# A graph network's first layer: who casts the edge counts to fp32r

## The chip, the cores and the metric

The kernel runs on one core of one Trainium2 chip. Its engines are TensorE (PE, matmuls, with its weight loads shown apart as PEld), VectorE (DVE), ScalarE (ACT), GpSimd (POOL) and SyncE (SP, which here only issues DMAs). The metric is the device time of one execution in microseconds (us), lower is better; each version is given as the median of its runs.

## The reference, cut to what matters

6250 nodes with 128 features and 200000 edges, sorted by destination. A layer norm and a relu, two graph convolutions (`gcn_conv`), and a second block with an edge network follow one another. The change is in the first `gcn_conv`:

```python
def gcn_conv(x, edge_index, W, b):
    src = concat([edge_index[0], loop]);  dst = concat([edge_index[1], loop])
    deg = segment_sum(ones_like(dst), dst, num_segments=n)
    dinv = where(deg > 0, rsqrt(maximum(deg, 1.0)), 0.0)
    norm = dinv[src] * dinv[dst]
    h = x @ W
    msg = h[src] * norm[:, None]
    out = segment_sum(msg, dst, num_segments=n)
    return out + b

h = relu(gcn_conv(x, edge_index, W1, b1))
h = relu(gcn_conv(h, edge_index, W2, b2))
```

The segment sum is the same as a product with the matrix of edge counts: how many edges go from source s to destination d.

## The kernel before

The 6250 nodes are 49 blocks of 128 (the last one partly filled). Destinations are worked on in 13 groups of four blocks, 512 columns (`NG`, `G`, `GC`; the last group has one block), sources in seven chunks of seven blocks (`NCH`, `CH`). A pair of group and chunk is one turn of the loop, 91 in all, of which 84 have four destination blocks (nj = 4) and 7 have one.

The edges of each pair of blocks lie in slots, one per partition (`tab`). `first_layer` builds the count matrix and uses it at once; the second layer reads it back from HBM. For one chunk:

- VectorE spreads the slot numbers (`ids`, L1065) into `ids2`, and compares them with a row of numbers, `iotaN`, which gives one-hot matrices in bf16 (`hot`, L1075; L1084 where nj = 1). Two instructions per chunk: 4096 columns for the first four source blocks (`oh4`) and 3072 for the other three (`oh3`). Both inputs are in SBUF. Each of the two one-hot areas exists once.
- TensorE multiplies source and destination one-hots (`count`, L1166), 128 columns each, in four parts (`PART`: two, two, two and one source blocks) into two PSUM tiles `pA` that take turns.
- ScalarE evicts each part to `blk` in bf16 (L1235), two buffers by the chunk's parity. The blocks 4 to 6 it also casts straight from PSUM to `cnt3` in fp32r (L1240). SP writes `blk` to HBM for the second layer (L1255).
- The blocks 0 to 3 are cast from `blk` to `cnt4` in fp32r, 2048 columns, by VectorE (`cast`, L1096). VectorE does this one chunk late: chunk n's cast stands behind the compares of chunk n + 1.
- TensorE adds the products of the node table `gr` (in two parts, high and low) with the counts into `pO` (`add`, L1176), 512 columns each, one chunk late as well: six adds for `cnt3`, and four and four for `cnt4`, between the counting parts of the next chunk.
- Once per group VectorE scales the group's own rows (`scaled`, L1100) and the finished sum (`scale_sum`, L1106, from PSUM), TensorE adds the own product (L1153), and ScalarE applies bias and relu (L1226).

The order on each engine is written out by hand, and semaphores tie the engines: `b_ev` counts ScalarE's evictions (four per chunk), `b_ex` its casts, `b_cast` the casts to `cnt4`, `b_agg4` the adds that have read it, `b_mm` the counting parts. TensorE waits for `b_cast` behind its third counting part. ScalarE waits for the cast of the chunk two before, ahead of writing the same `blk`.

GpSimd makes constants at the start (L187 to L215) and works in the last stage of the kernel: there, per group, two tensor_tensor of 512 f32 columns (L1765, L1770) prepare a base that VectorE adds in four scalar_tensor_tensor of 128 columns (L1753, both tensors in SBUF), after a tensor_tensor from PSUM (L1747).

Of the kernel before, what the change touches and what calls it, by code (L numbers as in the profile page):

```python
# [21 lines left out]
P = 128  # L22
# [3 lines left out]
G = 4  # L26
NG = -(-NB // G)
NBP = NG * G
GC = G * P
CH = 7  # L30
NCH = NB // CH
# [13 lines left out]
def gnn(nc, x, src, dst, W1, b1, W2, b2, Wn, bn, We, be, Wl, bl, out):  # L45
    f32, bf16, i32 = mybir.dt.float32, mybir.dt.bfloat16, mybir.dt.int32
    f32r = mybir.dt.float32r
# [16 lines left out]
    with ctx:  # L64
        def sb(name, shape, dt, c=ctx):
            return c.enter_context(nc.sbuf_tensor(name, shape, dt))
# [7 lines left out]
        def wait(eng, s, value):  # L74

            if not isinstance(value, int) or value > 0:
                eng.wait_ge(s, value)  # L77
# [21 lines left out]
        ctl = sb("ctl", [1, 64], i32)  # L99
        FLAG = 60  # L100
# [917 lines left out]
        def first_layer(W, bias):  # L1018
            cb = ExitStack()
            with cb:  # L1020
# [4 lines left out]
                blk = [area[:, NA + NO + i * CH * GC:NA + NO + (i + 1) * CH * GC].rearrange(  # L1025
                    "p (i n) -> p i n", n=GC) for i in range(2)]
                gT = area[:, :].bitcast(f32)[:, 0:NBP * P]
                ids2 = [sb(f"b_ids{i}", [P, CH, 2 * G, 2], bf16, cb) for i in range(2)]
                cnt4 = sb("b_cnt4", [P, G, GC], f32r, cb)
                cnt3 = sb("b_cnt3", [P, CH - G, GC], f32r, cb)  # L1030
                hs = [sb(f"b_hs{i}", [P, GC], f32, cb) for i in range(2)]
                sc = [sb(f"b_sc{i}", [P, GC], f32, cb) for i in range(2)]
# [4 lines left out]
                NPT = len(PART)  # L1037
# [16 lines left out]
                def before(g, c, nj):  # L1054
                    if c:
                        return g, c - 1, nj
                    return g - 1, NCH - 1, G

                with nc.Block() as block:
                    @block.vector  # L1060
                    def _(dve):
                        flag = dve.value_load(ctl[0:1, FLAG:FLAG + 1], min_val=0, max_val=1)
# [26 lines left out]
                                        ALU.is_equal)  # L1089
                                last.then_inc(made, 1)  # L1090

                        def cast(g, c, p, nj):
                            n = g * NCH + c
                            dve.wait_ge(b_ev, n * NPT + 2)
                            wait(dve, b_agg4, n)
                            nc.vector.tensor_copy(cnt4[:, :, 0:nj * P], blk[p][:, 0:G, 0:nj * P]).then_inc(b_cast, 1)  # L1096

                        def scaled(g, q, nj):
                            wait(dve, b_own, g - 1)
                            nc.vector.tensor_tensor(hs[q][:, 0:nj * P], hT[:, ds(g * GC, nj * P)],  # L1100
                                                    dinvT[:, ds(g * GC, nj * P)], ALU.mult).then_inc(b_hs, 1)

                        def scale_sum(g, q, nj):
                            dve.wait_ge(b_own, g + 1)
                            wait(dve, b_out, g - 1)
                            nc.vector.tensor_tensor(sc[q][:, 0:nj * P], pO[q][:, 0:nj * P],  # L1106
                                                    dinvT[:, ds(g * GC, nj * P)], ALU.mult).then_inc(b_sc, 1)

                        def chunk(g, q, c, p, nj, first):
                            if c == 0:  # L1110
                                scaled(g, q, nj)
                            if c == 2 and not (isinstance(g, int) and g == 0):
                                scale_sum(g - 1, 1 - q, G)
                            ids(g, c, p, nj)
                            dve.wait_ge(b_ids, g * NCH + c + 1)
                            hot(g, c, p, nj, 0, b_oh4)
                            hot(g, c, p, nj, 1, b_oh3)
                            if not first:
                                cast(*before(g, c, nj)[:2], 1 - p, before(g, c, nj)[2])
                        with dve.If(flag > 0):  # L1120
                            each(dve, chunk)
                            cast(NG - 1, NCH - 1, (NCH - 1) % 2, 1)
                            scale_sum(NG - 1, 0, 1)
                        with dve.Else():
                            with dve.Fori(0, NG) as g:
# [21 lines left out]
                    @block.tensor  # L1147
                    def _(pe):
                        flag = pe.value_load(ctl[0:1, FLAG:FLAG + 1], min_val=0, max_val=1)

                        def own(q, nj, start):

                            return nc.tensor.matmul(pO[q][:, 0:nj * P], W[:, :], hs[q][:, 0:nj * P],  # L1153
                                                    start=start, stop=True, skip_group_check=True)

                        def count(g, c, t, nj):
                            n = g * NCH + c
                            i0, w = PART[t]
                            u = i0 // G
                            pe.wait_ge((b_oh4, b_oh3)[u], n + 1)  # L1160
                            wait(pe, b_ev, n * NPT + t - 1)
                            if t < 2:
                                wait(pe, b_ex, n * 2 - 1 + t)
                            for i in range(w):
                                for j in range(nj):
                                    last = nc.tensor.matmul(pA[t % 2][:, i, j * P:(j + 1) * P],  # L1166
                                                            ohe[u][:, i0 - u * G + i, 2 * j, :],
                                                            ohe[u][:, i0 - u * G + i, 2 * j + 1, :],
                                                            start=True, stop=True)
                            last.then_inc(b_mm, 1)  # L1170

                        def add(g, q, c, nj, i0, i1):
                            t = cnt4 if i0 < G else cnt3
                            for i in range(i0, i1):
                                for part in range(2):
                                    last = nc.tensor.matmul(  # L1176
                                        pO[q][:, 0:nj * P], gr[:, c * CH + i, part, :], t[:, i % G, 0:nj * P],
                                        start=c == 0 and i == G and part == 0, stop=False, skip_group_check=True)
                            return last

                        def chunk(g, q, c, p, nj, first):
                            if first:
                                count(g, c, 0, nj)
                                count(g, c, 1, nj)
                                count(g, c, 2, nj)
                                count(g, c, 3, nj)
                                return
                            gb, cb_, njb = before(g, c, nj)
                            qb = q if c else 1 - q
                            nb = gb * NCH + cb_  # L1190
                            count(g, c, 0, nj)
                            count(g, c, 1, nj)
                            if cb_ == 0:
                                wait(pe, b_sc, gb - 1)
                            pe.wait_ge(b_ex, nb * 2 + 2)
                            add(gb, qb, cb_, njb, G, CH).then_inc(b_agg3, 1)
                            count(g, c, 2, nj)
                            pe.wait_ge(b_cast, nb + 1)
                            add(gb, qb, cb_, njb, 0, 2)
                            count(g, c, 3, nj)  # L1200
                            add(gb, qb, cb_, njb, 2, G).then_inc(b_agg4, 1)
                            if c == 0:
                                pe.wait_ge(b_hs, gb + 1)
                                own(qb, njb, False).then_inc(b_own, 1)

                        with pe.If(flag > 0):
                            each(pe, chunk)
                            nb = NG * NCH - 1
                            pe.wait_ge(b_ex, nb * 2 + 2)
                            add(NG - 1, 0, NCH - 1, 1, G, CH).then_inc(b_agg3, 1)  # L1210
                            pe.wait_ge(b_cast, nb + 1)
                            add(NG - 1, 0, NCH - 1, 1, 0, G).then_inc(b_agg4, 1)
                            pe.wait_ge(b_hs, NG)
                            own(0, 1, False).then_inc(b_own, 1)
                        with pe.Else():
                            with pe.Fori(0, NG) as g:
                                pe.wait_ge(b_hs, g + 1)
                                own(0, G, True).then_inc(b_self, 1)

                    @block.scalar  # L1220
                    def _(act):
# [39 lines left out]

        table_block("t1", W1s)
        first_layer(W1s, b1c)
        table_block("t2", W2s)
        gcn_block("g2", W2s, b2c)
# [546 lines left out]
```

## Time and profile before

| | |
|---|---|
| median of 3 runs | 3036.55 us (3033.74 to 3036.67) |
| profiled execution, its own time | 3035.97 us |
| its span, first to last instruction | 3034.1 us |
| mean granted TensorE clock | 0.943 |
| `first_layer` in the span | from about 557 to 1059 us |

The profile is one execution, recorded by instruction. Times in it are from the span's start. "Busy" is the time in which an engine had at least one instruction running; instructions of one engine overlap a little, so the distance from one start to the next is what a step takes up. Idle time is put down to the semaphore that came last.

### The profile page before, as it was taken

What the parts mean: (1) busy time and instruction counts of PE and PEld (TensorE: products, weight loads), DVE (VectorE), ACT (ScalarE), POOL (GpSimd) and SP (SyncE); (2) the same over time, 40 slices, a digit from 0 to 9 for tenths busy, and PEclk for the clock granted to TensorE, in tenths of its full rate; (3) what the DMA queues carried; (4) which work ended last, traced back from release to release, by engine and by line L of the source; (5) the groups of instructions that cost most, each with busy time, mean ns of one, the idle gap of its engine ahead of it and who ended that gap; (6) DMA issues with size and microseconds to landing.
All of it is one profiled execution on the core that took longest, in us unless ns stands there. A gap on an engine that the chain in (4) does not pass through costs nothing. (4 is left out here: it accounts for less than half of the span.)

```text
span 3034.1 us, 79903 instructions
## 1 busy us (share of the span) xinstructions
PE 2727.6 (90%) x30272; PEld 2274.3 (75%) x30272; DVE 2575.6 (85%) x2853; ACT 1630.6 (54%) x2721; POOL 39.6 (1%) x50
## 2 busy tenths in 40 slices
PE   5777775799999989996879999999999999999995
PEld 3666663666666768884558888888888888888885
DVE  8999996899999866666339999999999999999997
ACT  1111111688888710002337777777777777777773
POOL 1000000000000000000000000000000000000003
PEclk8888885899999999997879999999999999999999
DMA  2000000243443468880124444444444444445443
GB/s 73 3 3 3 3 3 1 86 170 159 163 163 158 142 207 278 277 261 16 49 100 114 116 111 113 113 112 114 112 112 114 111 113 113 111 114 112 112 103 133
DMA packets 170408, 339.06 MB, mean 112 GB/s; under 512 B 34786, under 2 KB 133226, under 8 KB 170346
## 3 DMA queue, kind: packets, MB, share of 16 engines
q1 hardware_dynamic: 168474, 337.63, 38.2%
q8 instruction: 40, 0.66, 0.1%
q10 hardware_dynamic: 1872, 0.59, 0.1%
q14 instruction: 22, 0.18, 0.0%
HBM read 248.24 MB, written 89.92 MB: 111 GB/s over the span
## 5 line engine op out<-in xcount | busy, mean ns | idle before, releaser
L1579 PE MATMUL pD<-nega,pick 128*128 128x128 bf16 x7203 | 798.0, 220 | 9.4 <-DVE pick L1492 9.4
L1582 PE MATMUL pD<-gp,pick 128*128 128x128 bf16 x7203 | 794.9, 219 | 0.0
L1595 PE MATMUL pAg<-msg,put 128*128 128x512 f32 x2401 | 643.4, 407 | 2.4 <-DVE msg L1513 2.4
L1579 PEld LDWEIGHTS pD<-nega,pick 128*128 128x128 bf16 x7203 | 494.1, 98 | 90.7 <-issue 80.3
L1643 ACT ACTIVATE msg<-pD 128x896 fp32r<-128x896 f32 x343 | 315.7, 920 | 373.7 <-PE pD L1582 373.7
L1582 PEld LDWEIGHTS pD<-gp,pick 128*128 128x128 bf16 x7203 | 503.9, 98 | 0.0
L1595 PEld LDWEIGHTS pAg<-msg,put 128*128 128x128 f32 x2401 | 426.2, 189 | 79.7 <-issue 3.0
L1509 DVE TENSOR_TENSOR msg<-pD,msg 128x896 fp32r<-128x896 f32 x343 | 374.4, 1092 | 120.1 <-ACT msg L1643 118.3
L1500 DVE TENSOR_TENSOR put<-iotaF,slotA 128x896 fp32r<-128x896 f32 x343 | 371.5, 1083 | 0.0
L1513 DVE SCALAR_TENSOR_TENSOR msg<-pD,msg 128x896 fp32r<-128x896 f32 x343 | 370.5, 1080 | 0.0
L1235 ACT ACTIVATE b_area<-b_pA 128x1024 bf16<-128x1024 f32 (+1 forms) x364 | 310.8, 884 | 81.5 <-PE b_pA L1166 79.3
L1176 PE MATMUL b_pO<-b_cnt,gr 128*128 128x512 f32 (+1 forms) x1274 | 350.7, 404 | 0.1
L1075 DVE TENSOR_TENSOR b_area<-iotaN,b_ids 128x4096 bf16<-128x4096 bf16 (+1 forms) x168 | 335.5, 2023 | 15.3 <-PE b_pA L1166 3.4
L1647 ACT ACTIVATE msg<-msg 128x896 fp32r<-128x896 f32 x343 | 326.8, 953 | 10.9
L1654 ACT ACTIVATE seen<-pick 128x896 bf16<-128x896 bf16 x343 | 320.0, 933 | 0.0
L940 PE MATMUL g_p<-g_cnt,gr 128*128 128x512 f32 (+1 forms) x1274 | 286.6, 386 | 7.4 <-DVE g_cnt L977 7.4
L940 PEld LDWEIGHTS g_p<-g_cnt,gr 128*128 128x128 f32 x1274 | 232.9, 189 | 59.3 <-DVE g_cnt L977 7.6
L977 DVE CAST g_cnt<-g_ring 128x2048 fp32r<-128x2048 bf16 (+3 forms) x182 | 183.5, 1039 | 96.9 <-PE g_p L940 93.6
L1492 DVE TENSOR_SCALAR pick<-pick,idCol 128x1792 bf16<-128x1792 bf16 x343 | 232.0, 676 | 15.3 <-DMA pick<-slot_rows 15.3
L1176 PEld LDWEIGHTS b_pO<-b_cnt,gr 128*128 128x128 f32 x1274 | 216.0, 191 | 30.4 <-ACT b_cnt L1240 0.3
L1166 PEld LDWEIGHTS b_pA<-b_area 128*128 128x128 bf16 x2401 | 139.2, 98 | 124.8 <-issue 87.9
L1166 PE MATMUL b_pA<-b_area 128*128 128x128 bf16 x2401 | 195.5, 221 | 39.2 <-ACT b_cnt L1240 31.8
(198 smaller groups left out, 2555.9 us busy)
## 6 DMA issues: line engine op xcount, KB each, us to landing
pick<-slot_rows SPq DMA_DIRECT2D x686, 224.0 KB, 3.5
adj<-b_area SPq DMA_DIRECT2D x84, 896.0 KB, 3.5
g_ring<-adj SPq DMA_DIRECT2D x84, 512.0 KB, 4.5
g_ring<-adj SPq DMA_DIRECT2D x84, 384.0 KB, 4.2
outer<-h_yo SPq DMA_DIRECT2D x13, 512.0 KB, 2.6
gp<-outer SPq DMA_DIRECT2D x9, 512.0 KB, 5.3
out<-f_w SPq DMA_DIRECT2D x12, 256.0 KB, 2.3
f_yb<-outer SPq DMA_DIRECT2D x4, 512.0 KB, 5.5
```

The lines of the kernel that those rows point to most:

```text
L940: last = nc.tensor.matmul(pO[p][:, 0:nj * P], gr[:, u // 2 * CH + u % 2 * G + i, part, :], counts(p, u)[:, i, 0:nj * P], start=u == 0 and ...
L1075: nc.vector.tensor_tensor(ohe[u].rearrange("p i w (r t) -> p (i w) r t", t=2), iotaN[:, :].rearrange("p (r t) -> p r t", t=2).unsqueeze(1) ...
L1166: last = nc.tensor.matmul(pA[t % 2][:, i, j * P:(j + 1) * P], ohe[u][:, i0 - u * G + i, 2 * j, :], ohe[u][:, i0 - u * G + i, 2 * j + 1, :] ...
L1176: last = nc.tensor.matmul(pO[q][:, 0:nj * P], gr[:, c * CH + i, part, :], t[:, i % G, 0:nj * P], start=c == 0 and i == G and part == 0, st ...
L1500: nc.vector.tensor_tensor(put[p][:, :, :], iotaF[:, :].unsqueeze(1).to_broadcast([P, CH, P]), slotA[q][:, c * CH:(c + 1) * CH].unsqueeze(2 ...
L1509: nc.vector.tensor_tensor(msg[p][:, :, 1, 1, :], pD[p][:, 0:CH, :], msg[p][:, :, 0, 1, :].bitcast(f32), ALU.subtract).then_inc(e_low, 1)
L1513: nc.vector.scalar_tensor_tensor(out=msg[p][:, :, 1, 0, :], in0=pD[p][:, 0:CH, :], scalar=0.0, in1=msg[p][:, :, 0, 0, :].bitcast(f32), op0 ...
L1579: nc.tensor.matmul(pD[p][:, k, :], pick[c][:, k * P:(k + 1) * P], nega[q][:, t, :], start=t == 0, stop=False)
L1582: last = nc.tensor.matmul(pD[p][:, k, :], pick[c][:, COLS + k * P:COLS + (k + 1) * P], gp[:, c * CH + k, t, :], start=False, stop=t == 2)
L1595: last = nc.tensor.matmul(pAg[q][:, :, :, :].rearrange("p t v d -> p (t v d)"), put[p][:, k, :], msg[p][:, k, :, :, :].rearrange("p t v d ...
L1647: nc.scalar.activation(msg[p][:, :, 0, 0, :], msg[p][:, :, 0, 1, :].bitcast(f32), ACT.Relu).then_inc(e_hi, 1)
L1654: nc.scalar.activation(seen[:, :], pick[c][:, 0:COLS], ACT.Copy, accum_out=cntE[:, ds(a * NCH + c, 1)]).then_inc(e_cnt, 1)
```

## The change

GpSimd gets a block of its own in `first_layer`, which makes the cast of the blocks 0 to 3 to fp32r for every chunk, in a loop written out over the 91 chunks. It waits until ScalarE has evicted the first two parts of the chunk, and until the adds of the chunk two before have read the buffer. `cnt4` becomes two buffers that take turns, and TensorE's adds pick theirs by parity. VectorE's cast and its two calls go. Shape, types and number of the casts stay.

```diff
-                cnt4 = sb("b_cnt4", [P, G, GC], f32r, cb)
+                cnt4 = [sb(f"b_cnt4{i}", [P, G, GC], f32r, cb) for i in range(2)]
...
-                        def cast(g, c, p, nj):
-                            n = g * NCH + c
-                            dve.wait_ge(b_ev, n * NPT + 2)
-                            wait(dve, b_agg4, n)
-                            nc.vector.tensor_copy(cnt4[:, :, 0:nj * P], blk[p][:, 0:G, 0:nj * P]).then_inc(b_cast, 1)
-
...
                             hot(g, c, p, nj, 0, b_oh4)
                             hot(g, c, p, nj, 1, b_oh3)
-                            if not first:
-                                cast(*before(g, c, nj)[:2], 1 - p, before(g, c, nj)[2])
                         with dve.If(flag > 0):
                             each(dve, chunk)
-                            cast(NG - 1, NCH - 1, (NCH - 1) % 2, 1)
                             scale_sum(NG - 1, 0, 1)
...
-                            t = cnt4 if i0 < G else cnt3
+                            t = cnt4[(q + c) % 2] if i0 < G else cnt3
...
+                    @block.gpsimd
+                    def _(pool):
+                        flag = pool.value_load(ctl[0:1, FLAG:FLAG + 1], min_val=0, max_val=1)
+                        with pool.If(flag > 0):
+                            for n in range(NG * NCH):
+                                nj = G if n < (NG - 1) * NCH else 1
+                                p = n % 2
+                                pool.wait_ge(b_ev, n * NPT + 2)
+                                wait(pool, b_agg4, n - 1)
+                                nc.gpsimd.tensor_copy(cnt4[p][:, :, 0:nj * P],
+                                                      blk[p][:, 0:G, 0:nj * P]).then_inc(b_cast, 1)
```

## Rows read from the trace of the kernel before

**Rows 1.** The page, part 1: busy us, share of the span, instructions.

```profile
PE 2727.6 (90%) x30272; PEld 2274.3 (75%) x30272; DVE 2575.6 (85%) x2853; ACT 1630.6 (54%) x2721; POOL 39.6 (1%) x50
```

**Rows 2.** Windows: stretch, length, busy us of PE, PEld, DVE, ACT, POOL; PEclk, DMA.

```profile
640.00:1010.00 370.00, 346.33 (x2769) 257.43 (x2767) 359.40 (x282) 317.62 (x403) 0.00 (x0) 1.00 0.40 163
1030.00:1060.00 30.00, 26.25 (x208) 21.85 (x205) 17.25 (x49) 18.10 (x52) 0.00 (x0) 0.95 0.42 116
```

**Rows 3.** Groups by form, 640 to 1010 us: busy us, mean ns, idle before.

```profile
L1075 DVE TENSOR_TENSOR b_area<-iotaN,b_ids 128x4096 bf16<-128x4096 bf16 x65 | 149.0, 2292 | 8.8
L1075 DVE TENSOR_TENSOR b_area<-iotaN,b_ids 128x3072 bf16<-128x3072 bf16 x66 | 115.8, 1754 | 1.8
L1096 DVE CAST b_cnt<-b_area 128x2048 fp32r<-128x2048 bf16 x66 | 80.5, 1219 | 0.0
L1106 DVE TENSOR_TENSOR b_sc<-b_pO,dinvT 128x512 f32<-128x512 f32 x10 | 6.8, 682 | 0.0
```

**Rows 4.** Waits, 640 to 1010 us: total us, times, longest.

```profile
ACT b_area L1235 <- PE b_pA L1166: 52.4, 75, 0.9
PE b_pA L1166 <- ACT b_cnt L1240: 23.7, 56, 0.4
```

**Rows 5.** Timeline of one chunk: start, length, engine, instruction.

```profile
804.43 1.06 PE L1166 MATMUL b_pA<-b_area 128*128 128x128 bf16 x16
...
804.70 1.22 DVE L1096 CAST b_cnt<-b_area 128x2048 fp32r<-128x2048 bf16 x1
805.08 1.94 ACT L1235 ACTIVATE b_area<-b_pA 128x1024 bf16<-128x1024 f32 x2 [0.60 <-PE b_pA L1166]
...
805.83 0.68 DVE L1106 TENSOR_TENSOR b_sc<-b_pO,dinvT 128x512 f32<-128x512 f32 x1
806.43 0.27 DVE L1065 COPY b_ids<-tab 128x112 bf16 x1
...
806.84 3.96 DVE L1075 TENSOR_TENSOR b_area<-iotaN,b_ids 128x4096 bf16<-128x4096 bf16 x2
...
808.42 0.77 PEld L1176 LDWEIGHTS b_pO<-b_cnt,gr 128*128 128x128 f32 x4
...
810.72 1.22 DVE L1096 CAST b_cnt<-b_area 128x2048 fp32r<-128x2048 bf16 x1
```

**Rows 6.** The line of the cast: min, median, max ns, first and last start.

```profile
L1096 DVE CAST b_cnt<-b_area x91: 418/1219/1226, 565.9 to 1055.9; 128x2048 fp32r<-128x2048 bf16 x84, 128x512 fp32r<-128x512 bf16 x7
```

**Rows 7.** GpSimd's groups by form, whole span: busy us, mean ns.

```profile
L1770 POOL TENSOR_TENSOR f_b<-f_b,xN 128x512 f32<-128x512 f32 x12 | 15.2, 1268 | 0.9
L215 POOL TENSOR_SCALAR_AFFINE_SELECT step<-step 36x4608 bf16<-36x4608 bf16 x1 | 4.3, 4282 | 0.0
L208 POOL MEMSET step<- 36x4608 bf16 x1 | 3.9, 3932 | 0.0
L1770 POOL TENSOR_TENSOR f_b<-f_b,xN 128x128 f32<-128x128 f32 x1 | 0.5, 454 | 0.1
L1765 POOL TENSOR_TENSOR f_b<-f_yb,has 128x128 f32<-128x128 f32 x1 | 0.4, 400 | 0.8 <-DVE f_w L1753 0.8
L196 POOL TENSOR_SCALAR_AFFINE_SELECT tri<-onesb 128x128 bf16<-128x128 bf16 x1 | 0.3, 298 | 0.0
```

**Rows 8.** Last stage: lines L1753, L1747 (min/median/max ns), and timelines.

```profile
L1753 DVE SCALAR_TENSOR_TENSOR f_w<-f_v,rcnt,f_b x49: 337/346/1434, 2986.3 to 3030.3; 128x128 f32<-128x128 f32 x49
...
L1747 DVE TENSOR_TENSOR f_v<-f_p,gp x9: 676/677/692, 2983.7 to 3018.1; 128x512 f32<-128x512 f32 x9
...
3000.86 1.14 DVE L1753 SCALAR_TENSOR_TENSOR f_w<-f_v,rcnt,f_b 128x128 f32<-128x128 f32 x4 [7.87 <-DMA out<-f_w]
...
3002.17 1.04 POOL L1765 TENSOR_TENSOR f_b<-gp,has 128x512 f32<-128x512 f32 x1 [7.22 <-DVE f_w L1753]
3002.64 2.59 DVE L1753 SCALAR_TENSOR_TENSOR f_w<-f_v,rcnt,f_b 128x128 f32<-128x128 f32 x4
...
3003.29 1.27 POOL L1770 TENSOR_TENSOR f_b<-f_b,xN 128x512 f32<-128x512 f32 x1
```

## The prediction

> **What bounds the kernel now.** I began with the first part of the page [rows 1]: TensorE is busy 90% of the span, VectorE 85%, GpSimd 1%. Those shares mix stages, so I cut the span into its stages with the table of windows [rows 2]. The edited function's cast runs from 565.9 to 1055.9 us [rows 6]; inside that stage, 640 to 1010 us is a steady stretch at full granted clock in which VectorE is busy 359.40 of 370 us (97%), TensorE 346.33 and ScalarE 317.62. The reader should see there that VectorE has no air and the two others have some. The list of groups for that stretch [rows 3] counts 66 casts, so one chunk takes 370 / 66 = 5.61 us. The waits of the same stretch [rows 4] name TensorE and ScalarE waiting for each other (52.4 and 23.7 us) and no VectorE wait at all among the leading ones. VectorE is therefore the bound, and the loop turns at the speed at which it issues.
>
> The timeline of VectorE [rows 5] gives what each step takes as a slot, start to next start (durations overlap by about 0.1 us, so slots are what add up): cast 804.70 to 805.83 = 1.13; once in seven chunks the scaling of the sum, to 806.43 = 0.60, and I put the scaling of the own rows, as many columns, at another 0.60, so 1.20 / 7 = 0.17 per chunk; ids copy 806.43 to 806.84 = 0.41; the two one-hot compares (L1075) to 810.72 = 3.88. Sum 1.13 + 0.17 + 0.41 + 3.88 = 5.59, against the 5.61 counted.
>
> **What the change takes away.** The cast leaves VectorE: 84 full casts of 1.22 us and 7 small ones of 0.42 us [rows 6]. As slots that is 1.13 us of 5.59, and VectorE alone would need 4.46. The small ones lie at the end, where VectorE idles almost half the time (17.25 busy of 30 us in 1030 to 1060) [rows 2], so I count these seven chunks at nothing; if that cover is gone they cost at most a few us. No DMA is moved and the SP queue keeps its order. POOL's queue is otherwise empty here, so nothing stands behind its two waits. The second buffer removes the need for the adds of the chunk before to be over; no row shows that wait for full chunks, so it is worth nothing now.
>
> **What it adds: the cast on GpSimd.** No row of before has a GpSimd copy; four forms bound it [rows 7, 8]. Below: a memset, which only writes, 3932 ns for 4608 elements, 0.85 ns each, hence 1.75 us for 2048, called 1.8. One input, one output: affine_select in bf16, 298 ns at 128 elements and 4282 at 4608, slope 0.89 ns, hence 0.30 + 1920 x 0.89 = 2.00 us. Above: the two tensor_tensor of the last stage, 400 to 1040 ns (1.04 us in [rows 8]) and 454 to 1268 ns from 128 to 512 elements, slopes 1.67 and 2.12 ns, hence 1.04 + 1536 x 1.67 = 3.6 us and 1.27 + 1536 x 2.12 = 4.5 us. I take 2.0 us, the row that also reads one stream and writes one; 1.8 and 4.5 stay as ends.
>
> A price that stands on a page alone: the Trainium skill, "GPSIMD Engine Reference", § 3.1, gives 1.8 cycles per element at 1.2 GHz as the best case of a GpSimd loop; 2048 elements would be 3.07 us, an estimate from that page, against 2.0 us from the affine_select row, which ran at 0.89 ns per element.
>
> **What it collides with.** In the last stage GpSimd and VectorE already run side by side [rows 8]. L1753 (VectorE, two SBUF inputs, 128 elements) has a median of 346 ns; the one set of four that has no GpSimd instruction beside it takes 1.14 us; with GpSimd's tensor_tensor beside it the set takes 2.59 us, and the single longest takes 1434 ns, the length of L1770 (1268 ns) [rows 7] plus some 0.17. L1747, whose first input is in PSUM, holds 676 to 692 ns throughout. GpSimd's own two, 1.04 and 1.27 us, add up to 2.31 us. So while GpSimd reads SBUF, a VectorE instruction with two SBUF inputs stands still, and it is VectorE that pays. In the set at 3002.64 GpSimd covers 0.57 + 1.27 = 1.84 us of VectorE's time and VectorE loses 2.59 - 1.14 = 1.45: each of two held instructions gets back about 0.2 us, its fixed part passing under GpSimd's end. The first layer's compares (L1075) have two SBUF inputs (iotaN, ids2) and fill 3.88 of 5.60 us. Whether the bf16 compare is held as the f32 one is, no row shows; I take it that it is.
>
> The Trainium skill ("SBUF — State Buffer", § SBUF: two separate sides) speaks against this change in the same sense: VectorE and GpSimd share one pair of SBUF ports as an exclusive lock held for a whole instruction, and a VectorE instruction with two SBUF inputs needs it against a GpSimd instruction that reads SBUF. It names no data type; by it the compares are held too. Without such a lock the sum would be the first rival's.
>
> **The sum.** With cast length c the chunk depends on where GpSimd gets in. (a) Behind the second compare: the ids copy (0.41) runs beside it and the next compare is held for the rest less 0.2, so 4.46 + c - 0.61 = 3.85 + c. (b) Between the two compares: nothing hides it, 4.46 + c - 0.2 = 4.26 + c. For c = 2.0 that is 5.85 and 6.26 us. The cast becomes due after ScalarE's second eviction, about 2.5 us behind the end of the first compare (from 804.43, where sixteen counting matmuls begin, to 805.08 + 1.94 = 807.02, where the two evictions end [rows 5]); a compare pair later moves by a cast each time, so I expect both placements in turn, and take the middle, 6.06. That is +0.45 us per chunk, x 84 = +38 us. On the profiled execution of 3035.97 us (span 3034.1 and 1.9 around it) this gives 3074; that execution is 0.6 us from the median of 3036.55, so I leave it there.
>
> Is anything else late first? In (a) the cast ends c behind the second compare; TensorE does eight counting matmuls, waits for the cast, and then has two sets of four adds (four weight loads take 0.77 us) with four counting matmuls between (a quarter of the 1.06 us for sixteen, 0.27) [rows 5], 0.77 + 0.27 + 0.77 = 1.8, before it takes up the next chunk: c + 1.8 behind the compare, while VectorE's next compare ends at c + 2.29 - 0.2 = c + 2.1. The two keep that order whatever c is, so TensorE adds little, but only some 0.3 us is to spare; irregular chunks could cost 0.1 to 0.2 us each, up to +17 us. ScalarE's wait for the cast of two chunks before is over 2 us early. So the likeliest case runs from +0.24 x 84 = +20 to +0.65 x 84 + 17 = +72: 3056 to 3108.
>
> **The rivals.** First, faster: the compares aren't held (their bf16 streams leave GpSimd room, or it gets in only where VectorE doesn't need it). Then VectorE needs 4.46 and the next bound is TensorE, busy 346.33 / 66 = 5.25 us, or ScalarE, 317.62 / 66 = 4.81 [rows 2, 3]. Taking 5.25, because ScalarE waits for TensorE more than the reverse [rows 4]: -0.36 x 84 = -30, 3006 us; with 4.81 it would be -67, 2969 us. For it: both have idle time now, and no row shows a held bf16 compare. Against: L1753's stretch from 346 to 1434 ns. The side is decided by whether a GpSimd cast costs VectorE more than the 1.13 us it gave back.
>
> Second, slower by much: held as forecast, but the cast is slow, because the conversion from bf16 to fp32r goes element by element at the rate of the tensor_tensor rows. c = 3.6 gives 7.45 to 7.86 us per chunk, +155 to +189 us, 3191 to 3225; c = 4.5 gives up to +265, 3301. By the 3.07 us worked out from the Trainium skill's page it would be 6.92 to 7.33, +110 to +144, 3146 to 3180. For it: GpSimd's f32 rows. Against: affine_select at 0.89 ns.
>
> Third, no change: the lock holds, but the cast settles behind the second compare every time and is 1.8 us long: 3.85 + 1.8 = 5.65, +3 us, 3039. Every step must fall well. That the change doesn't do what it says I rule out: the cast is the same 2048 columns, and it leaves VectorE's list.
>
> **How the numbers follow.** Held, c near 2 (3056 to 3108): 0.58. Held and slow, c from 2.6 up: 0.20, of which 0.15 with c below 3.6. No change (3030 to 3042): 0.07. Not held, faster: 0.15. The predicted time is the first case's, 3074. The range runs from 3030 to 3195: it leaves out the faster case and the slowest 0.05. About 0.2%, 6 us, is what a measurement of this kernel can tell from no change; slower 0.78, within it 0.07, faster 0.15.
>
> **What would show it.** In the profile after: the cast under POOL with a mean near 2.0 us (3 or more: second rival); the mean of L1075's two shapes up from 2292 and 1754 ns, by about 1.4 to 1.8 us per chunk together, with short ones unchanged where no cast runs beside; if they stay at 2292 and 1754, the lock step is wrong and the first rival holds. VectorE still over 95% busy in the steady stretch, 5.9 to 6.3 us per chunk, and the stage longer by 20 to 70 us. The later stages unchanged. The prediction is wrong if the compares don't stretch, if the cast is far from 2 us, or if TensorE's wait for the cast appears as a large row of its own.

## The result and the profile after

The changed kernel takes 3065.64 us (median of 4 runs, 3064.97 to 3066.75), the kernel before 3036.61 beside it: 1.0096 times as long, 95% interval 1.008 to 1.0112. The change makes the kernel slower by 29 us. The forecast was 3074 (+38), range 3030 to 3195.

The profile after, by the same views. First the table of windows (stretch, length, busy us of PE, PEld, DVE, ACT, POOL, then clock and DMA), to be held against [rows 2]:

```profile
640.00:1010.00 370.00, 330.22 (x2610) 241.26 (x2608) 360.10 (x202) 301.29 (x380) 176.80 (x62) 1.00 0.37 152
640.00:1030.00 390.00, 348.19 (x2746) 254.41 (x2744) 379.69 (x214) 316.68 (x399) 184.40 (x65) 1.00 0.38 153
```

VectorE is as busy as before, 360.10 of 370 us, though it makes 202 instructions there and not 282; TensorE fell from 346.33 to 330.22. The groups by form, 640 to 1030 us (busy us, mean ns, idle before), answer to [rows 3]:

```profile
L1075 DVE TENSOR_TENSOR b_area<-iotaN,b_ids 128x4096 bf16<-128x4096 bf16 x65 | 186.5, 2869 | 8.8
L1220 POOL CAST b_cnt<-b_area 128x2048 fp32r<-128x2048 bf16 x65 | 184.4, 2837 | 206.1 <-ACT b_area L1238 206.1
L1075 DVE TENSOR_TENSOR b_area<-iotaN,b_ids 128x3072 bf16<-128x3072 bf16 x65 | 174.0, 2677 | 1.7 <-PE b_pA L1157 1.7
```

The compares grew from 2292 to 2869 ns and from 1754 to 2677 ns, 0.58 + 0.92 = 1.50 us per chunk, for work that is unchanged. VectorE got 1.13 us of cast off its list and 1.50 us of standing still on it.

How long a chunk takes is read best from the scaling of the sum, which VectorE makes once in seven chunks. In the profile before it starts at 805.83 [rows 5] and again at

```profile
845.39 0.68 DVE L1106 TENSOR_TENSOR b_sc<-b_pO,dinvT 128x512 f32<-128x512 f32 x1
```

and in the profile after at

```profile
819.15 0.68 DVE L1100 TENSOR_TENSOR b_sc<-b_pO,dinvT 128x512 f32<-128x512 f32 x1
...
861.20 0.68 DVE L1100 TENSOR_TENSOR b_sc<-b_pO,dinvT 128x512 f32<-128x512 f32 x1
```

That is 39.56 / 7 = 5.65 us per chunk before and 42.05 / 7 = 6.01 after, 0.36 more. The 5.61 of the prediction came from counting the casts that fall into a window of 370 us; 65.4 chunks fit there, and 66 casts do.

The timeline of VectorE, 840 to 865 us (start, length, instruction), answers to [rows 5]:

```profile
843.70 5.42 DVE L1075 TENSOR_TENSOR b_area<-iotaN,b_ids 128x4096 bf16<-128x4096 bf16 x2
849.04 0.68 DVE L1094 TENSOR_TENSOR b_hs<-hT,dinvT 128x512 f32 x1
849.65 0.27 DVE L1065 COPY b_ids<-tab 128x112 bf16 x1
850.05 5.66 DVE L1075 TENSOR_TENSOR b_area<-iotaN,b_ids 128x4096 bf16<-128x4096 bf16 x2
855.63 0.28 DVE L1065 COPY b_ids<-tab 128x112 bf16 x1
```

The timeline of GpSimd in the same stretch:

```profile
843.41 1.90 POOL L1220 CAST b_cnt<-b_area 128x2048 fp32r<-128x2048 bf16 x1 [1.65 <-ACT b_area L1238]
850.33 3.76 POOL L1220 CAST b_cnt<-b_area 128x2048 fp32r<-128x2048 bf16 x1 [5.02 <-ACT b_area L1238]
855.50 1.96 POOL L1220 CAST b_cnt<-b_area 128x2048 fp32r<-128x2048 bf16 x1 [1.40 <-ACT b_area L1238]
```

Both placements of the forecast are here. At 843.41 the cast falls on the ids copy, runs in 1.90 us, and the pair behind it takes a slot of 849.04 - 843.70 = 5.34 us: 1.46 over the 3.88 of before. At 850.33 the cast is issued while the first compare runs. Half of its record of 3.76 us is waiting: that compare, 2.29 us long when nothing holds it, ends near 852.3, and the cast, 1.90 us of work, ends at 854.09. That pair has a slot of 5.58, 1.70 over.

### The profile page after: what moved, and what is told of

It is laid out like the page before. It is cut to its first block and busy times, and to the rows that moved or that the text cites. A ratio compares the mean times of both kernels' runs of the same rounds, so it can differ in the third digit from the quotient of the medians.

```text
span 3065.0 us, 79836 instructions
## 1 busy us (share of the span) xinstructions
PE 2735.5 (89%) x30272; PEld 2274.4 (74%) x30272; DVE 2600.1 (85%) x2762; ACT 1633.4 (53%) x2721; POOL 284.7 (9%) x141
## 5 line engine op out<-in xcount | busy, mean ns | idle before, releaser
L1075 DVE TENSOR_TENSOR b_area<-iotaN,b_ids 128x4096 bf16<-128x4096 bf16 (+1 forms) x168 | 457.3, 2754 | 15.0 <-PE b_pA L1157 4.9
L1220 POOL CAST b_cnt<-b_area 128x2048 fp32r<-128x2048 bf16 (+1 forms) x91 | 245.1, 2694 | 825.5 <-ACT b_area L1238 825.5
```

The costliest lines, as they stand in the source:

```text
L1075: nc.vector.tensor_tensor(ohe[u].rearrange("p i w (r t) -> p (i w) r t", t=2), iotaN[:, :].rearrange("p (r t) -> p r t", t=2).unsqueeze(1) ...
```

## The experiments

Each edit is to the kernel before or to the changed kernel, as named. Times are medians; the ratio is to the kernel before beside it, with its 95% interval. The lines of an edit that matter are shown, `...` stands for others.

**The second buffer alone.**

```diff
-                cnt4 = sb("b_cnt4", [P, G, GC], f32r, cb)
+                cnt4 = [sb(f"b_cnt4{i}", [P, G, GC], f32r, cb) for i in range(2)]
...
-                            wait(dve, b_agg4, n)
+                            wait(dve, b_agg4, n - 1)
...
```

> The kernel before with cnt4 as two buffers and the cast still on VectorE: the buffer part of the change alone. Both theories (GpSimd's cast holds the compares; or GpSimd's cast only comes later and TensorE waits for it) expect no change: 3033 to 3040 us, L1075 at 2292 and 1754 ns. Only if the wait for the adds had counted would it be faster, by at most 4 us.

3035.82 us, ratio 0.9998 (0.9988 to 1.0008). The buffer part of the change is worth nothing, as both theories said; all that follows is about who casts.

**GpSimd only writes.**

```diff
-                                nc.gpsimd.tensor_copy(cnt4[p][:, :, 0:nj * P],
-                                                      blk[p][:, 0:G, 0:nj * P]).then_inc(b_cast, 1)
+                                nc.gpsimd.memset(cnt4[p][:, :, 0:nj * P].bitcast(f32), 0.0).then_inc(b_cast, 1)
```

> The changed kernel with GpSimd filling cnt4 with zeros in place of the cast, behind the same waits (the counts of blocks 0 to 3 are left out of the sum). Theory 1, GpSimd's reading holds the compares: with a write alone they stay at 2292 and 1754 ns. The time then tells what VectorE's 1.13 us per chunk are worth without a collision: about 3006 us if VectorE alone sets the pace, as I had worked out; 3030 to 3040 if a ring between TensorE and ScalarE takes 5.62 us per chunk by itself, as the spacing of the early chunks of before (578.53, 584.15, 589.77 us) suggests. Theory 2, any GpSimd access holds VectorE: the compares stretch by 1.5 us per chunk and the time stays near 3060. Theory 3, the later cast makes TensorE wait: the compares of the changed kernel are stretched by something else, and the time stays near 3065 whatever GpSimd does in that place.

3038.32 us, ratio 1.0006 (0.9997 to 1.0016). The groups by form, 640 to 1010 us:

```profile
L1075 DVE TENSOR_TENSOR b_area<-iotaN,b_ids 128x4096 bf16<-128x4096 bf16 x66 | 151.3, 2292 | 27.4 <-PE b_pA L1157 24.8
...
L1220 POOL MEMSET b_cnt<- 128x2048 f32 x66 | 119.4, 1809 | 254.4 <-ACT b_area L1237 254.4
L1075 DVE TENSOR_TENSOR b_area<-iotaN,b_ids 128x3072 bf16<-128x3072 bf16 x65 | 114.3, 1758 | 51.1 <-PE b_pA L1157 51.1
```

GpSimd works 1.81 us per chunk, nearly as long as the cast and behind the same wait for ScalarE, and the compares are back at 2292 and 1758 ns. So neither its presence, nor its writing, nor where it stands in the chain stretches them; its reading does. The time speaks as clearly against another step of mine: without a collision the kernel isn't at 3006 but where it was. VectorE now waits 76 us for TensorE's counting (24.8 + 51.1).

The Trainium skill ("SBUF — State Buffer", § SBUF: two separate sides) says that a VectorE instruction with two SBUF inputs contends with GpSimd for the port pair that they share only where the GpSimd instruction reads SBUF. The trace agrees: 2292 ns beside the memset, 2869 beside the cast.

**VectorE relieved, no GpSimd.**

```diff
-                            nc.vector.tensor_copy(cnt4[:, :, 0:nj * P], blk[p][:, 0:G, 0:nj * P]).then_inc(b_cast, 1)
+                            nc.vector.tensor_copy(cnt4[:, :, 0:2], blk[p][:, 0:G, 0:2]).then_inc(b_cast, 1)
...
```

> The kernel before with VectorE's cast cut to two columns per block (the rest of cnt4 stays zero, so the counts of blocks 0 to 3 are left out of the sum), all waits in place: what about 1 us less per chunk on VectorE is worth, with no GpSimd. If VectorE sets the pace alone: 84 x 0.36, about 3006 us, the next bound being TensorE's 5.25 us. If the ring between TensorE and ScalarE turns at 5.62 us by itself: 3030 to 3038 us, and VectorE's busy share falls to about 80%.

3036.96 us, ratio 1.0003 (0.9992 to 1.0014): a microsecond per chunk off VectorE is worth nothing. Its table of windows:

```profile
640.00:1010.00 370.00, 346.28 (x2767) 256.65 (x2766) 294.80 (x282) 317.18 (x403) 0.00 (x0) 1.00 0.40 161
```

Its waits (total us, times, longest):

```profile
DVE b_area L1075 <- PE b_pA L1168: 72.1, 112, 0.9
```

VectorE is down to 294.80 of 370 us and waits for TensorE in nearly every chunk. The timeline shows one:

```profile
811.63 0.61 PE L1168 MATMUL b_pA<-b_area 128*128 128x128 bf16 x8 [0.42 <-ACT b_cnt L1242]
...
812.05 1.65 PE L1178 MATMUL b_pO<-b_cnt,gr 128*128 128x512 f32 x6
...
813.54 0.62 PE L1168 MATMUL b_pA<-b_area 128*128 128x128 bf16 x8
...
813.97 1.18 PE L1178 MATMUL b_pO<-b_cnt,gr 128*128 128x512 f32 x4
814.20 1.02 ACT L1237 ACTIVATE b_area<-b_pA 128x1024 bf16<-128x1024 f32 x1 [0.87 <-PE b_pA L1168]
...
815.12 1.02 ACT L1242 ACTIVATE b_cnt<-b_pA 128x1024 fp32r<-128x1024 f32 x1
...
816.02 0.60 ACT L1237 ACTIVATE b_area<-b_pA 128x512 bf16<-128x512 f32 x1
...
816.22 0.62 PE L1168 MATMUL b_pA<-b_area 128*128 128x128 bf16 x8
816.50 0.62 ACT L1242 ACTIVATE b_cnt<-b_pA 128x512 fp32r<-128x512 f32 x1
...
817.26 0.61 PE L1168 MATMUL b_pA<-b_area 128*128 128x128 bf16 x8 [0.42 <-ACT b_cnt L1242]
```

This is a ring. TensorE's second counting part (811.63) waits for ScalarE's last cast, whose PSUM tile it reuses; six adds follow (812.05); only then comes the third counting part (813.54); ScalarE waits 0.87 us for it and makes four instructions (814.20 to 817.12); the next second counting part starts at 817.26. From 811.63 to 817.26 are 5.63 us, and neither VectorE nor GpSimd has a part in it; from scaling to scaling, with the extra work once in seven chunks, this kernel takes 5.66 us per chunk, and the kernel before 5.65. VectorE's 5.59 lay just under that: two bounds of nearly the same length, of which I had seen the shorter one.

**The cast forced behind the second compare of the next chunk.**

```diff
                                 wait(pool, b_agg4, n - 1)
+                                pool.wait_ge(b_oh3, min(n + 2, NG * NCH))
```

> The changed kernel with GpSimd waiting, for each cast, until the second compare of the next chunk is done. My sum gives this placement 3.85 + c, with c = 1.90 as measured 5.75, or 5.90 with the 0.15 us of semaphore that the trace shows; the changed kernel took 6.00. Theory 1 expects every pair of compares at about 5.42 us (none at 5.66), 84 x 0.1 = 8 us less than the changed kernel, 3055 to 3062. Theory 3 (the late cast makes TensorE wait) expects it to be slower than the changed kernel, over 3070, since every cast now comes later.

3060.57 us, ratio 1.008 (1.006 to 1.0101). Groups by form, 640 to 1010 us:

```profile
L1075 DVE TENSOR_TENSOR b_area<-iotaN,b_ids 128x4096 bf16<-128x4096 bf16 x62 | 228.4, 3684 | 10.0 <-PE b_pA L1157 1.9
...
L1221 POOL CAST b_cnt<-b_area 128x2048 fp32r<-128x2048 bf16 x63 | 124.2, 1972 | 250.5 <-DVE b_area L1075 242.6 <-ACT b_area L1239 4.3 <-PE b_pO L1167 3.6
L1075 DVE TENSOR_TENSOR b_area<-iotaN,b_ids 128x3072 bf16<-128x3072 bf16 x63 | 110.0, 1746 | 3.9 <-PE b_pA L1157 3.9
```

Its waits in the same stretch:

```profile
PEld b_pO L1167 <- POOL b_cnt L1221: 35.0, 51, 2.5
PE b_pO L1167 <- POOL b_cnt L1221: 26.0, 43, 2.3
```

The whole stretch now sits on the first compare, 3684 ns, 1.39 over; the second is untouched at 1746. From scaling to scaling (818.21 to 859.57) a chunk takes 41.36 / 7 = 5.91 us. My sum gave 5.75 with c = 1.90, and 5.90 with 0.15 us for the semaphore (the second compare ends at 800.40, the cast behind it starts at 800.55). TensorE waits long for the cast now (35.0 and 26.0 us), and still the kernel isn't slower than the changed one: TensorE's wait for the cast isn't what costs. Whether this placement is the better one the two intervals don't settle; the order of the numbers (5.91 against 6.01 us per chunk) is the one expected.

**A shorter cast on GpSimd.**

```diff
-                                nc.gpsimd.tensor_copy(cnt4[p][:, :, 0:nj * P],
-                                                      blk[p][:, 0:G, 0:nj * P]).then_inc(b_cast, 1)
+                                nc.gpsimd.tensor_copy(cnt4[p][:, 0, 0:nj * P],
+                                                      blk[p][:, 0, 0:nj * P]).then_inc(b_cast, 1)
...
```

> The changed kernel with GpSimd casting one block of four (512 of 2048 columns; the counts of blocks 1 to 3 are left out of the sum). By hold length: a cast of about 0.6 us costs the compares at most 0.6 - 0.2 = 0.4 us per chunk, nothing where it falls on the ids copy; VectorE then needs under 4.9 us and the ring of 5.62 sets the pace: 3030 to 3040 us. If each GpSimd instruction costs VectorE a fixed amount whatever its length, the compares stay stretched by 1.5 us and the time near 3060.

3034.30 us, ratio 0.9984 (0.9975 to 0.9994). The compares stand at 2292 and 1758 ns. That refutes a fixed charge per GpSimd instruction, but it doesn't measure the hold of a short one: the timeline shows where it went:

```profile
804.79 2.29 DVE L1075 TENSOR_TENSOR b_area<-iotaN,b_ids 128x4096 bf16<-128x4096 bf16 x1
...
806.00 1.55 POOL L1223 CAST b_cnt<-b_area 128x512 fp32r<-128x512 bf16 x1 [4.67 <-ACT b_area L1241]
...
807.60 1.76 DVE L1075 TENSOR_TENSOR b_area<-iotaN,b_ids 128x3072 bf16<-128x3072 bf16 x1 [0.52 <-PE b_pA L1157]
```

GpSimd is asked at 806.00 in the middle of a compare, waits for its end (807.08), and is done 0.47 us later, inside the 0.52 us in which VectorE waits for TensorE anyway.

**Opening the ring.** The next kernels have another order on TensorE: only two of the six adds stand ahead of the third counting part.

```diff
-                            add(gb, qb, cb_, njb, G, CH).then_inc(b_agg3, 1)
+                            add(gb, qb, cb_, njb, G, G + 1)
                             count(g, c, 2, nj)
+                            add(gb, qb, cb_, njb, G + 1, CH).then_inc(b_agg3, 1)
                             pe.wait_ge(b_cast, nb + 1)
```

On the kernel before:

> The kernel before with TensorE's order changed: of the six adds for cnt3 only the first two stand ahead of the third counting part, four behind it. If there is a ring (third counting part, four of ScalarE's instructions, second counting part of the next chunk, six adds, third counting part) of 5.62 us, this cuts some 0.8 us from it; VectorE then sets the pace at 5.59, and the time stays: 3030 to 3038 us. Without such a ring: no change either. It is the base for the next three.

3031.08 us, ratio 0.9982 (0.9972 to 0.9992), a small gain. The scalings show it:

```profile
800.27 0.69 DVE L1106 TENSOR_TENSOR b_sc<-b_pO,dinvT 128x512 f32<-128x512 f32 x1
...
839.46 0.68 DVE L1106 TENSOR_TENSOR b_sc<-b_pO,dinvT 128x512 f32<-128x512 f32 x1
```

A chunk takes 39.19 / 7 = 5.60 us in place of 5.65. VectorE's own sum is 5.59, so it now sets the pace; 84 x 0.05 = 4 us is most of the gain. So in the kernel before it was the ring that held the loop, and VectorE would have let it turn a little faster. With VectorE's short cast:

> The same order of TensorE, and VectorE's cast cut to two columns per block (the counts of blocks 0 to 3 are left out of the sum). The short cast alone gave nothing (3037). If the ring was what stopped it, the loop now turns at TensorE's or ScalarE's own pace, 4.8 to 5.25 us per chunk: 2970 to 3006 us. If no ring but TensorE's whole work was the bound, it stays above 3030.

3024.97 us, ratio 0.9965 (0.995 to 0.998). The short cast that was worth nothing is worth 6 us on this order. The two intervals overlap a little, but the traces agree: a chunk went from 5.60 to 5.48 us, where on the old order it stayed at 5.66. So the ring did stop it; but I missed the size, 5.48 and not 4.8 to 5.25. The order with the fourth counting part in front of all eight adds, and the short cast:

```diff
                             pe.wait_ge(b_cast, nb + 1)
-                            add(gb, qb, cb_, njb, 0, 2)
-                            count(g, c, 3, nj)
-                            add(gb, qb, cb_, njb, 2, G).then_inc(b_agg4, 1)
+                            add(gb, qb, cb_, njb, 0, G).then_inc(b_agg4, 1)
```

(with `count(g, c, 3, nj)` ahead of the wait)

> The second order of TensorE with VectorE's short cast (the counts of blocks 0 to 3 are left out of the sum), no GpSimd: where TensorE and ScalarE stand with VectorE out of the way. My prediction took 5.25 or 4.81 us per chunk; the first order came to 5.34. If the wait for the fourth part was what was left, 4.8 to 5.1 us: 2985 to 3010 us. If it stays at 5.3, 3020 to 3026, some other ring holds.

3025.47 us, ratio 0.9956 (0.9939 to 0.9972): no better, the second of the two cases that I had named. Its table of windows:

```profile
640.00:1010.00 370.00, 360.00 (x2864) 265.36 (x2862) 312.62 (x289) 328.13 (x417) 0.00 (x0) 1.00 0.41 168
```

TensorE's first two counting parts of two chunks, in its timeline:

```profile
809.06 1.07 PE L1168 MATMUL b_pA<-b_area 128*128 128x128 bf16 x16
...
814.39 1.07 PE L1168 MATMUL b_pA<-b_area 128*128 128x128 bf16 x16
```

TensorE comes round in 5.33 us in a plain chunk, 5.46 with the extra work of the scalings, and is busy 360 of 370 us. It may be full; that isn't shown, because in the same stretch ScalarE still waits 42.5 us for it. What is shown is that with VectorE out of the way the stage turns at 5.48 and 5.46 us on the two orders, 0.19 x 84 = 16 us under the kernel before at best: the first rival's 30 us appeared in none of these kernels. The changed kernel, with the first new order:

> The changed kernel (cast on GpSimd) with the same order of TensorE. If VectorE, held by GpSimd, sets the pace of 6.00 us, the new order gives nothing beyond some 0.05 us per chunk: 3058 to 3066 us, with L1075 still stretched. If the changed kernel is slow because TensorE gets the cast late and then has too much left to do, the new order shifts that and the time changes by over 10 us.

3069.51 us, ratio 1.01 (1.0083 to 1.0118), a little above what was expected, and no gain: the compares still take 2717 and 2649 ns. A chunk takes 6.08 us, and VectorE now also waits 14.4 us of 370 for TensorE. With the cast on GpSimd the old order of TensorE isn't what costs.

**A small copy on GpSimd in place of the cast.** VectorE keeps the cast; GpSimd makes the ids copy of 112 columns, behind the second compare of the chunk two before, and VectorE's copy goes:

```diff
...
+                                wait(pool, b_oh3, n - 1)
+                                nc.gpsimd.tensor_copy(
+                                    ids2[n % 2][:, :, 0:nj * 2, :],
+                                    tab[:, g * G:g * G + nj, :, c * CH:(c + 1) * CH].rearrange("p j v i -> p i (j v)")
+                                    .unsqueeze(3).to_broadcast([P, CH, nj * 2, 2])).then_inc(b_ids, 1)
```

With TensorE's old order:

> The kernel before with the ids copy on GpSimd and TensorE's old order: the other half of the run with both. If the ring of 5.62 us holds as long as the order does, VectorE's relief of some 0.3 us gives nothing: 3032 to 3040 us. If the gain of the run with both came from VectorE alone, 3028 or less.

3040.32 us, ratio 1.0003 (0.9994 to 1.0013): nothing, behind the ring. With the first new order:

> The kernel before with TensorE's new order, VectorE keeping its cast, and the small ids copy (112 columns, a slot of 0.41 us on VectorE) on GpSimd instead. A held instruction gets its fixed part of about 0.2 us back, so a GpSimd instruction of some 0.3 to 0.5 us should cost VectorE 0.1 to 0.3: 5.59 - 0.41 + 0.2 = 5.4 us per chunk, 3010 to 3028 us. If any GpSimd read beside the compares costs as much as it is long, 3036 or more.

3027.04 us, ratio 0.9957 (0.9943 to 0.9971), and with the second:

> The ids copy on GpSimd and a second order of TensorE: the fourth counting part stands ahead of all eight adds of cnt4, so that ScalarE's four instructions follow one another. In the run with both, ScalarE still waited for the fourth part and a chunk took 5.34 us. VectorE needs about 5.59 - 0.41 + 0.1 = 5.3 us, so at most a few us are left to win: 3020 to 3028 us. If VectorE is not the bound there, 3005 to 3018.

3016.73 us, ratio 0.9925 (0.9909 to 0.9942), below the 3020 to 3028 of the first case expected and inside the second, in which VectorE isn't the bound. This is the fastest kernel of the study, and it computes everything; it is 49 us below the changed one. A chunk takes 5.48 us with the first new order and 5.46 with the second, the same as with VectorE's short cast: the small relief buys all that the large one does. Of the 23 us about 16 are the loop's. The rest isn't explained: the kernel with the same order and the short cast turns as fast (5.46) and takes 9 us more, outside the first layer. GpSimd's group in the run with the first new order (busy us, mean ns, idle before):

```profile
L1222 POOL COPY b_ids<-tab 128x112 bf16<-128x112 bf16 x68 | 84.5, 1243 | 288.5 <-DVE b_area L1069 288.5
```

The timeline of the run with the second order:

```profile
806.48 0.32 POOL L1221 COPY b_ids<-tab 128x112 bf16<-128x112 bf16 x1 [5.03 <-DVE b_area L1069]
806.64 1.23 DVE L1090 CAST b_cnt<-b_area 128x2048 fp32r<-128x2048 bf16 x1 [0.23 <-PE b_pO L1169]
...
807.80 3.96 DVE L1069 TENSOR_TENSOR b_area<-iotaN,b_ids 128x4096 bf16<-128x4096 bf16 x2
```

Here the copy takes 0.32 us, starts 0.16 us ahead of VectorE's cast and costs nothing: the pair of compares is at 3.96 as before. With the first new order it is issued just behind the start of VectorE's cast, and its record is 1243 ns: there it is GpSimd that stands still, until the cast is over, and the compare behind it is hardly longer (2364 ns in the mean against 2292). Held in either direction, this short instruction is cheap; that it was the small step and not the large one that was worth moving is the reverse of what the busy times suggest.

**All loops side by side.** The mean distance from one scaling of the sum to the next, over 56 chunks from about 645 us on, and a seventh of it:

| kernel | us, seven chunks | us, one chunk |
|---|---|---|
| before; with two buffers | 39.58; 39.59 | 5.65 |
| VectorE's short cast; GpSimd's memset; GpSimd's shorter cast; ids copy on GpSimd | 39.62; 39.63; 39.62; 39.62 | 5.66 |
| first new order | 39.19 | 5.60 |
| first new order with short cast; with ids copy on GpSimd | 38.36; 38.38 | 5.48 |
| second new order with short cast; with ids copy on GpSimd | 38.22; 38.23 | 5.46 |
| cast forced late | 41.36 | 5.91 |
| changed; with first new order | 42.03; 42.58 | 6.01; 6.08 |

## Why the prediction was right, and where it was not

**The bound.** Half right. VectorE at 97% does set the pace once it gets longer, and that carried the forecast. That it was the bound of the kernel before was wrong: the ring of 5.63 us (5.66 with the extra work) stood just above its 5.59, and with the ring shortened the loop went to 5.60. The step that failed is the reading of [rows 4]: TensorE and ScalarE waiting for each other in turn, in every chunk, is how a ring looks, and I took it for air. The miscounted 5.61, next to 5.59, hid it. It cost the forecast little, because the sum sets VectorE's new length, which lies over both bounds, against the length that a chunk had. What it spoiled is the first rival: its -30 us was priced as if nothing but busy time stood behind VectorE, and taking the cast off gave nothing.

**The cast's length.** Forecast 2.0 us, bounds 1.8 and 4.5; measured 1.90 where nothing holds it. The affine_select row was the right neighbour, the tensor_tensor rows were not. The Trainium skill ("GPSIMD Engine Reference", § 3.1) calls 1.8 cycles per element the best case of a GpSimd loop, which would be 3.07 us, as an estimate; the same section has 1.03 cycles per element for the smallest loop bodies, an estimate of 1.76 us, which I had passed over. This cast needs 1.90 us for 2048 elements, near the second; the measurement decides.

**The length of the record.** My test for the slow rival was a mean of 3 us or more in POOL's row. It reads 2837 ns, and 0.94 us of that is waiting: the record begins when the cast is issued. A mean nearer to 3 than to 2 would by itself have spoken for the wrong case. The shortest records (1.90) give the work. The Trainium skill ("Perfetto Trace Analysis", § GPSIMD Engine Instruction) warns that a GpSimd span in a profile isn't reliable as a duration; the 3.76 us record above is a case of it.

**The hold.** Right: compares in bf16 are held as the f32 instruction of [rows 8] was. Forecast 1.39 and 1.80 us for the two placements, measured 1.46 and 1.70. The 0.2 us that a held instruction gets back is confirmed by the second (1.90 - 1.70); in the first the cast starts 0.12 us behind the ids copy. Both placements occur, as forecast.

**The sum.** Forecast +0.45 us per chunk, measured 6.01 - 5.65 = 0.36, over 84 chunks 30 us. The new length was met (6.06 forecast, 5.96 by the same sum with c = 1.90, measured 6.01); the rest is the old length, 5.65 and not 5.61. The first layer as a whole got longer by 26.6 us (VectorE's first instruction behind it starts at 1086.53 and started at 1059.95). Its last full-size compare moved by 28.4 us (from 1029.1 to 1057.5), so the small chunks of the end, put at nothing, gave back 1.8; the rest to 30 lies in the first chunks, which still came every 5.62 us (casts issued at 580.55, 586.18, 591.80) while VectorE used up a reserve of up to 0.77 us in front of its second compare. I had multiplied the steady difference by all 84.

**TensorE behind the cast.** I put its path from the cast to the next chunk at 1.8 us, from the distances of weight loads. The matmuls of the short-cast kernel give 816.22 - 813.97 = 2.25 us, which is no longer under VectorE's 2.1. It did no harm: in the changed kernel VectorE's compares wait 1.7 us of 390 for TensorE, and 3.9 + 1.9 of 370 even where every cast was forced late.

**The rivals.** The faster one (0.15) is refuted twice over: the compares are held, and had they not been, the write-only and short-cast kernels show 3038 and 3037 us, not 3006. The slow one fell with c = 1.90. "No change" needed a cast of 1.8 us always on the ids copy; forced behind the second compare, where most of it still falls on the next one, the kernel took 3060.57.

**What stays open.** The stages behind the first layer, which no edit touches, take 1973.3 to 1978.5 us in the fourteen profiles (1978.5 after, 1974.2 before), and why is not known; so a few us between two kernels say nothing of the loop unless its own period has changed too. Holding was shown by taking the read away; that it is a port and not another shared part is not told apart by these runs.

## What to carry to other kernels

Work moved from VectorE to GpSimd was not off VectorE here, where both read SBUF and VectorE's compares have two SBUF inputs: cost such a move as GpSimd's own length, less 0.2 us and less what falls on other VectorE work, against the slot given back. Here that is 1.5 against 1.13. Short steps that fit a gap are the ones to try. Before an engine at 97% is called the bound, time the rings: follow one buffer round its engines and compare that period with the engine's sum. And take the period from starts that are a whole number of turns apart; a count in a window can be off by one, which here was the size of the difference between the two bounds.

## What the runs showed of the hardware

The hold runs in both directions: a bf16 compare (2.29 us) keeps a GpSimd cast waiting (records of 3.76 us for 1.90 us of work), a VectorE cast with one SBUF input keeps a GpSimd copy waiting (1243 ns for 0.32), and a GpSimd cast keeps the compares waiting (up to 1.70 us per chunk). VectorE's ids copy, which has one SBUF input, runs beside a GpSimd cast in its usual time (0.28 us at 855.63, inside the cast from 855.50). A GpSimd memset of 1.81 us does none of this. GpSimd's bf16 to fp32r cast runs at 1.90 / 2048 = 0.93 ns per element, close to its affine_select and its memset [rows 7].
